# A reordered attention and mixing stage: recentring first, other places for maxima, scores, shares and mixing products

**Profile.** The page is one execution under the profiler, slowest core; times in us unless marked ns, Lnnn a source line. Parts: engine busy times, 40 slices in busy tenths (PEclk is TensorE's granted clock), DMA queues, the critical chain, the costliest instruction groups (busy, mean ns, idle before and its releaser), DMA issues. The chain is left out here.

```text
span 2380.0 us, 34649 instructions
## 1 busy us (share of the span) xinstructions
PE 2239.7 (94%) x11190; PEld 1815.5 (76%) x11190; DVE 1543.0 (65%) x3824; ACT 1069.2 (45%) x2275; POOL 1012.8 (43%) x1124
## 2 busy tenths in 40 slices
PE   6898898999999999999997987999999999999998
PEld 5554676888888888877785765888888888888886
DVE  6777565777777777756565464656565666666665
ACT  2456333545554454535353331545454545454444
POOL 5430714444445363767663010625353434434341
PEclk9899999999999999999998998999999999999999
DMA  9500573010101111020201282010101010101000
GB/s 347 203 1 10 211 269 117 10 62 9 62 19 52 32 39 45 26 68 20 70 6 54 118 319 79 18 54 26 62 9 62 9 62 9 62 9 62 27 32 32
DMA packets 74168, 165.26 MB, mean 69 GB/s; under 512 B 4721, under 2 KB 38897, under 8 KB 67442
## 3 DMA queue, kind: packets, MB, share of 16 engines
q1 hardware_dynamic: 73650, 162.95, 19.5%
q10 hardware_dynamic: 432, 1.32, 0.1%
HBM read 113.40 MB, written 72.61 MB: 78 GB/s over the span
## 5 line engine op out<-in xcount | busy, mean ns | idle before, releaser
L1776 DVE TENSOR_TENSOR pT<-psum,pT 128x512 fp32r<-128x512 f32 x576 | 386.8, 688 | 258.1 <-ACT pT L1824 255.8
L1676 POOL TENSOR_TENSOR probs_even<-probs_even,rinv 128x1024 f32<-128x1024 f32 (+2 forms) x192 | 241.1, 1257 | 572.3 <-DVE rinv L1767 572.2
L1824 ACT ACTIVATE pT<-psum 128x512 fp32r<-128x512 f32 x576 | 329.2, 596 | 307.8 <-PE psum L1885 307.7
L1762 DVE CUSTOM_DVE_ANT_0 psum<-psum,causal 128x256 f32<-128x256 f32 (+7 forms) x512 | 385.6, 767 | 35.6 <-PE psum L97 31.8
L1815 ACT ACTIVATE probs_even<-psum,nmax 128x1024 f32<-128x1024 f32 (+3 forms) x256 | 204.5, 799 | 247.0 <-DVE nmax L1762 243.6
L1676 POOL TENSOR_TENSOR probs_odd<-probs_odd,rinv 128x896 f32<-128x896 f32 (+2 forms) x192 | 198.6, 1042 | 246.9 <-DVE rinv L1767 246.9
L95 PE MATMUL psum<-keys,q 128*128 128x512 f32 (+3 forms) x768 | 265.5, 346 | 3.7 <-DVE q L1717 2.8
L97 PE MATMUL psum<-keys,q 128*128 128x512 f32 (+3 forms) x768 | 262.1, 341 | 0.0
L96 PE MATMUL psum<-keys,q 128*128 128x512 f32 (+3 forms) x768 | 261.8, 341 | 0.0
L95 PE MATMUL psum<-pT,vals 128*128 128x512 f32 x576 | 256.3, 445 | 4.2 <-DVE pT L1776 0.4
L1815 ACT ACTIVATE probs_odd<-psum,nmax 128x896 f32<-128x896 f32 (+3 forms) x256 | 176.7, 691 | 148.1 <-DVE nmax L1762 145.2
(11 more groups left out here) (299 smaller groups left out, 4441.0 us busy)
## 6 DMA issues: line engine op xcount, KB each, us to landing
k_parts<-kv_out SPq DMA_DIRECT2D x32, 512.0 KB, 4.5
wq<-wq_copy SPq DMA_DIRECT2D x16, 1024.0 KB, 4.8
wo<-wo_copy SPq DMA_DIRECT2D x16, 1024.0 KB, 4.8
v_parts<-kv_out SPq DMA_DIRECT2D x32, 512.0 KB, 4.0
keys<-k_parts SPq DMA_DIRECT2D x32, 512.0 KB, 4.5
vals<-v_parts SPq DMA_DIRECT2D x64, 256.0 KB, 3.0
acc<-in_x SPq DMA_DIRECT2D x4, 1024.0 KB, 12.1
xn_later<-xn SPq DMA_DIRECT2D x1, 2048.0 KB, 14.3
```

Of the source, the lines that this page charges most:

```text
L1676: pool.tensor_tensor(p, p, rinv[:, u, h:h + 1].to_broadcast([P, (TB - u) * P]), ALU.mult).then_inc(p_ok, 1)
L1762: dve.tensor_tensor_reduce(out=row, in0=row, in1=causal[:, S - n:S], scale=-1.0, scalar=-2 * MASKED, op0=ALU.add, op1=ALU.min, accum_out=n ...
L1776: dve.tensor_tensor(pT[:, n % PT_SLOTS, 1, :], bank[T_BANK + n % 2], f32(pT[:, n % PT_SLOTS, 0, :]), ALU.subtract).then_inc(t_lo, 1)
L1824: act.activation(pT[:, n % PT_SLOTS, 0, :], bank[T_BANK + n % 2], ACT.Copy).then_inc(t_hi, 1)
```

**Timings so far.**

| what | us |
|---|---|
| median of three runs | 2381.04 (2376.98 to 2386.32) |
| profiled execution, its time | 2381.8 |
| profiled execution, its span | 2380.0 |
| the stage that is changed, from the trace | about 84 to 238 |
| first and last sum of the Sinkhorn halves in it | 85.8 and 190.7 |
| the four copies of the branch input (L725) begin | 112.35, 141.74, 170.62, 200.86 |
| PE and DVE busy in 135 to 163 | 25.72 and 19.97 of 28.00 |
| PE and DVE busy in 213 to 238 | 21.55 and 21.32 of 25.00 |
| DVE idle until the last unit's first head product (215.56) | 10.76 |

**Computes.**

```python
q, k, v = qkv[:, :, 0], qkv[:, :, 1], qkv[:, :, 2]
attn = softmax(einsum('bqd,bkd->bqk', q, k) * scale)
out = einsum('bqk,bkd->bqd', attn, v) @ Wo + bo

H_res = sinkhorn_log(H_res_logits)          # 4x4 per token, 50 iterations
H_pre, H_post = softmax(H_pre_logits), softmax(H_post_logits)
H_res = (1.0 - g) * I + g * H_res
x_pre = einsum('btnc,btn->btc', x_streams, H_pre)
y = x_pre @ W_branch
x_mixed = einsum('btij,btjc->btic', H_res, x_streams)
y_distributed = einsum('btc,btn->btnc', y, H_post)
x = x + attention + x_mixed + y_distributed
```

**Patch.** The recentring of the Sinkhorn kernel (logarithms, sum, exponential) comes before the first half of the stage, not after 18; one loop of 68 halves follows. The first two maxima come before the loop, the next two after halves 1 and 3, the others every five halves. Each tile's shares follow its exponential. The first scores of the next unit come before the head products of the last one, and the branch input stands between the two pairs of head products. The last unit's head products go to four banks, and DVE adds them after its mixing. ScalarE's first four mixing products are placed among the last unit's copies, with eight slots of their own. The high parts of five weights are copied at other places.

```diff
-        FIRST_MAX, PER_UNIT = 3, 17
-        BY_ACT, SHARE_SLOTS = range(TB - 3, TB), UQ
-        CHUNKS = (SINKHORN_ITERS - SINKHORN_CHUNK - EARLY_HALVES // 2, SINKHORN_CHUNK)
+        FIRST_MAX, PER_UNIT, HALVES = 7, 20, 2 * SINKHORN_ITERS - EARLY_HALVES
+        BY_ACT, SHARE_SLOTS = range(TB - 3, TB), 8
+        slots = placed(nc, "slots", XT, [P, SHARE_SLOTS, NS, D])
+        def out_bank(t):
+            return bank[(7, 6, 0, 1)[t % UQ] if t >= NT - UQ else 7 - t % 2][:]
...
         @block.vector
-            between = {0: [(weights_max, 0)], 2: [(weights, 0)], 5: [(gates, 0)], 9: [(later_head, 0)]}
-            for t in range(NT):
-                at = FIRST_MAX + PER_UNIT * (t // UQ)
-                k = t % UQ
-                between.setdefault(at + 4 * k, []).append((maximum, t))
-                between.setdefault(at + 4 * k + 3, []).append((invert, t))
-                between.setdefault(at + PER_UNIT + (14 if t // UQ < UNITS - 1 else 5) + k, []).append((add_heads, t))
+            between = {0: [(weights, 0)], 1: [(maximum, 2)], 3: [(maximum, 3)], 4: [(gates, 0)], 5: [(later_head, 0)],
+                       6: [(invert, t) for t in range(UQ)]}
+            for t in range(UQ, NT):
+                at = FIRST_MAX + PER_UNIT * (t // UQ - 1) + 5 * (t % UQ)
+                between.setdefault(at, []).append((maximum, t))
+                between.setdefault(min(at + 7, HALVES - 1), []).append((invert, t))
+            for t in range(NT - UQ):
+                between.setdefault(FIRST_MAX + PER_UNIT * (t // UQ + 1) + (1, 1, 3, 4)[t % UQ], []).append((add_heads, t))
+            weights_max(0)
+            dve.wait_ge(logs_ok, 2)
+            after(dve.tensor_tensor(Z[:], Z[:], wide_rows(lrow[:]), ALU.add))
+            dve.tensor_tensor(Z[:], Z[:], wide_cols(lcol[:]), ALU.add).then_inc(z_ok, 1)
             for k in range(PARTS):
...
+                dve.memset(part_of(col, k), 1.0).then_inc(factor_ok[k], 1)
+            maximum(0)
+            maximum(1)
+            for half in range(HALVES):
...
+            for t in range(NT - UQ, NT):
+                add_heads(t)
             for n, t in enumerate(BY_ACT):
...
         @block.scalar
+            act.activation(lrow[:], row[:], ACT.Ln).then_inc(logs_ok, 1)
+            act.activation(lcol[:], col[:], ACT.Ln).then_inc(logs_ok, 1)
+            act.wait_ge(z_ok, 1)
+            act.activation(K[:], Z[:], ACT.Exp).then_inc(k_ok, 1)
...
                             act.activation(pT[:, n % PT_SLOTS, :], bank[n % 2][:], ACT.Copy).then_inc(t_ok, 1)
+                            if unit == UNITS and j % 2:
+                                product(j // 2)
...
-                        if t == 1:
-                            share(0)
-                        if t == 2:
+                        share(t)
+                        if t == UQ:
                             act.wait_ge(chain, LATER_HEAD)
...
+                        if unit == 2:
+                            if qt == 0:
+                                act.wait_ge(m.ffn_in, 16 * 5)
+                            weight_high(wf_h[:, qt, :], wf_l[:, qt, :])
+                            if qt:
+                                high, low = m.right[0][qt - 1]
+                                weight_high(high[:], low[:])
...
-            act.wait_ge(part_mm, (NS + 1) * len(BY_ACT))
-            high, low = m.right[0][-1]
-            act.activation(high[:], f32(low[:]), ACT.Copy).then_inc(m.ffn_hi, 1)
+            for e in range(TB // 2, (NS + 1) * len(BY_ACT)):
+                product(e)
+                if e == SHARE_SLOTS:
+                    weight_high(dn_h[:], dn_l[:])
 
         @block.tensor
+                if unit + 1 < UNITS:
+                    scores(UQ * unit + UQ)
                 if unit:
                     pe.wait_ge(o_ok, unit)
...
+                    head_out(UQ * unit - UQ)
+                    head_out(UQ * unit - UQ + 1)
                 if unit < UNITS:
                     branch_in(unit)
+                if unit:
+                    head_out(UQ * unit - UQ + 2)
+                    head_out(UQ * unit - UQ + 3)
```

More of the change, by code:

```diff
@@ L543, in layer0_mix @@
         part_ok, part_mm, added = sem("b_part"), sem("b_partmm"), sem("b_added")
-        RW_MAX, RW_DONE, GATE, LATER_HEAD = 2, 5, 8, 13
+        RW_MAX, RW_DONE, GATE, LATER_HEAD = 2, 6, 9, 14
         TURNS, WEIGHS = ((0, 1, 2), (3, 4), (5, 6), (7,)), ((0,), (1, 2), (3, 4), (5, 6, 7))
-        FIRST_MAX, PER_UNIT = 3, 17
-        BY_ACT, SHARE_SLOTS = range(TB - 3, TB), UQ
-        CHUNKS = (SINKHORN_ITERS - SINKHORN_CHUNK - EARLY_HALVES // 2, SINKHORN_CHUNK)
+        FIRST_MAX, PER_UNIT, HALVES = 7, 20, 2 * SINKHORN_ITERS - EARLY_HALVES
[3 more added lines that the diff above has]
+            return bank[(7, 6, 0, 1)[t % UQ] if t >= NT - UQ else 7 - t % 2][:]
         block = ctx.enter_context(nc.Block())
@@ L573, in _ @@
         def _(pool):
[L574 to L583, removed]
+            pool.wait_ge(k_ok, 1)
+            with pool.Fori(0, HALVES // 2) as it:
+                for half in range(2):
+                    for k in range(PARTS):
+                        factor = wide_rows(part_of(row, k)) if half else wide_cols(part_of(col, k))
+                        pool.wait_ge(factor_ok[k], it * 2 + (1 + half))
+                        pool.tensor_tensor(part_of(T, k), part_of(K, k), factor, ALU.mult).then_inc(scaled[k], 1)
         @block.vector
@@ L638, in add_heads @@
                 dve.wait_ge(p_inv, t + 1)
-                dve.scalar_tensor_tensor(out=x1[:, t, :], in0=bank[7 - t % 2][:], scalar=rinv[:, t:t + 1], in1=x1[:, t, :],
+                dve.scalar_tensor_tensor(out=x1[:, t, :], in0=out_bank(t), scalar=rinv[:, t:t + 1], in1=x1[:, t, :],
                                          op0=ALU.mult, op1=ALU.add).then_inc(x1_ok, 1)
-            between = {0: [(weights_max, 0)], 2: [(weights, 0)], 5: [(gates, 0)], 9: [(later_head, 0)]}
-            for t in range(NT):
-                at = FIRST_MAX + PER_UNIT * (t // UQ)
-                k = t % UQ
-                between.setdefault(at + 4 * k, []).append((maximum, t))
-                between.setdefault(at + 4 * k + 3, []).append((invert, t))
-                between.setdefault(at + PER_UNIT + (14 if t // UQ < UNITS - 1 else 5) + k, []).append((add_heads, t))
@@ L650, in _ @@
-            for k in range(PARTS):
[L651 to L669, removed]
-                for k in range(PARTS):
-                    dve.wait_ge(factor_ok[k], before + part + 1 + 2 * count)
-                if part == 0:
-                    dve.sem_inc(factors, 1)
@@ new lines, in _ @@
+            weights_max(0)
+            dve.wait_ge(logs_ok, 2)
+            after(dve.tensor_tensor(Z[:], Z[:], wide_rows(lrow[:]), ALU.add))
+            dve.tensor_tensor(Z[:], Z[:], wide_cols(lcol[:]), ALU.add).then_inc(z_ok, 1)
+            for k in range(PARTS):
+                dve.memset(part_of(col, k), 1.0).then_inc(factor_ok[k], 1)
+            maximum(0)
+            maximum(1)
+            for half in range(HALVES):
+                for k in range(PARTS):
+                    by = turned_part(part_of(T, k)) if half % 2 else part_of(T, k)
+                    dve.wait_ge(scaled[k], half + 1)
+                    dve.tensor_reduce(part_of(sm, k), by, AX.X, ALU.add).then_inc(summed[k], 1)
+                    dve.wait_ge(summed[k], half + 1)
+                    dve.reciprocal(part_of(col if half % 2 else row, k), part_of(sm, k)).then_inc(factor_ok[k], 1)
+                for step, t in between.pop(half, ()):
+                    step(t)
@@ L674, in _ @@
+            for k in range(PARTS):
+                dve.wait_ge(factor_ok[k], 1 + HALVES)
             ours = T[:, 0:TB]
@@ L681, in _ @@
             dve.wait_ge(mix_ok, 1)
-            mixes, at = 0, 2 * sum(CHUNKS)
+            mixes, at = 0, HALVES
             ready = {t: (x1_ok, t + 1) for t in range(TB)}
@@ L708, in _, with share @@
         def _(act):
+            act.activation(lrow[:], row[:], ACT.Ln).then_inc(logs_ok, 1)
+            act.activation(lcol[:], col[:], ACT.Ln).then_inc(logs_ok, 1)
+            act.wait_ge(z_ok, 1)
+            act.activation(K[:], Z[:], ACT.Exp).then_inc(k_ok, 1)
+            act.wait_ge(chain, RW_MAX)
+            act.activation(rw[:], rw[:], ACT.Exp).then_inc(rw_exp, 1)
             act.wait_ge(gate_in, 16)
             act.activation(gate[:, 1:2], gate[:, 0:1], ACT.Exp, scale=-1.0).then_inc(gate_ok, 1)
[L711 to L721, removed]
+            def share(t):
+                if t == 0:
+                    act.wait_ge(chain, RW_DONE)
+                if t >= UQ:
+                    act.wait_ge(xp_mm, t // UQ)
+                for j in range(NS):
+                    act.activation(shares[:, t % UQ, j, :], xn[:, t, j * D:(j + 1) * D], ACT.Copy,
+                                   scale=rw[:, t, 0, j:j + 1]).then_inc(xp_ok, 1)
             def turn_xp(n):
@@ L729, in take_y, with product, weight_high @@
```

(43 more changed lines are left out.)

**Forecast.** No engine full: an attention unit, about 29 us, loops through PE, DVE and ACT, with Sinkhorn halves in DVE's gaps. Savings 5 + 3.5 + 0.6 + 1.2 - 1 = 9.3 us give 2371.5 us, range 2361 to 2380.

**Outcome.** The edit hardly moved the run time (-0.32%).

| | before | after |
|---|---|---|
| median | 2381.85 us (2376.98 to 2386.32, 20 runs) | 2375.14 us (2367.13 to 2379.31, 20 runs) |
| ratio, 95% interval | | 0.9968 (0.9959 to 0.9976) |
| profiled execution, its span | 2380.0 us | 2373.9 us |
| first scores of the stage / first statistics of the next | 84.86 / 238.07 | 85.58 / 234.18 |
| branch-input copies, counted from the first scores | 27.5, 56.9, 85.8, 116.0 | 22.0, 51.1, 81.9, 112.7 |

The first statistics are DVE's first operation of the next stage; the branch-input copies are ScalarE's, one for each unit. One execution of all those named here was slow, 4292.72 us in the last experiment, and the ratios leave it out.

A forecast was written before the change was run, and what follows sets the result against it.

The forecast's parts named there:

- The likeliest class (within 0.5%): Whole kernel: time within 0.5% of before, chance 0.57, against 0.37 for faster by over 0.5% and 0.06 for slower.
- the recentring that leaves the unit's end: Start of the stage: recentring, about 3.3 us in mid-chain, leaves the first unit's end; first branch input at about 107.5, 5 us saved.
- About 1 us a unit, 1.5 with the weight copies: 3.5 us saved: Three later units: shares spread behind the exponentials mostly take the share block and ACT's idle time off the path.
- The last exponential was to come about 2 us later: Later units: five halves instead of four between maxima give 5.4 us a tile, not 4.3; next scores hide part.
- The block of shares at 133.03: Later units, on ACT: this 4.8 us block mostly leaves the path, as shares are spread behind the exponentials.
- The tail: Stage's end: PE's own, 16.7 us from 219.13 until ACT's last wait ends; ScalarE's early products cannot shorten it.
- 0.6 us from head products that no longer wait for DVE: Last unit: the head products stop waiting for DVE, 0.6 us saved.
- 1.2 us from the copy of dn_h: Last unit: the copy of dn_h leaves the stage's end, 1.2 us saved.
- 1 us for ScalarE's early products: Last unit: ScalarE's early mixing products cost the turned copies about 1 us and cannot shorten the tail.
- The way to the other side: Last unit: Sinkhorn chain comes after its first turns, ScalarE holds turned copies; some 15 us lost, about 2387 us; slower 0.06.
- Later stages see nothing but an earlier start: Stages after the changed one: they only start earlier and are otherwise unaffected; no separate term in the sum.

The follow-up runs named there:

- the last experiment: The changed kernel with the recentring put back into the Sinkhorn loop after 8 halves: 2374.72 us, ratio to the kernel before 0.9977 (0.9967 to 0.9987).

**Why the prediction was right on the time, and where a step of it failed.**

The forecast was 2371.5 us, faster by 9.3 us; measured were 2375.14 us, faster by 7.6 us (5.7 to 9.8). The likeliest class (within 0.5%) and the range, 2361 to 2380 us, hold it. That the total came so near is in part luck: the changed stage gained 4.6 us in the traces and not 9.3, and the other 3.0 us of the measured gain lie outside it or in the scatter.

- **Main cause of the gain: the first unit's maxima are taken as soon as its scores stand.** Its last exponential came at 107.96 us and with the logarithms behind it held ScalarE, and with it the first branch-input copy, until 112.35. Now the exponential comes at 101.28, and the copy waits only for TensorE. It stands 22.0 us behind the stage's first scores in place of 27.5. Forecast were 5 us from this, measured 5.5 (107.58 us against the forecast 107.5, but the stage itself began 0.7 us later). The prediction named the recentring that leaves the unit's end, and not the early maxima. The recentring alone brings nothing: moved first on the kernel before, it puts that exponential off to 111.30 us, and the kernel takes 2381.63 us. Put back after 8 halves in the changed kernel, it leaves the copy 23.1 us behind the first scores, so 4.4 of the 5.5 us stay without it. (That kernel took 2374.72 us: its order lost 2.3 us up to the second unit's copy of the weighed values, and its clock, full behind the first idle gap, gave 2.6 back.) The maxima were not run alone. The shares that now follow each exponential did not bring it by the rows: they end at 103.65 us, where the block of sixteen ended at 102.94, and right behind the second exponential of the changed kernel that block would end at about 101 us (96.16 + 4.77, an estimate).
- **The step that failed: "About 1 us a unit, 1.5 with the weight copies: 3.5 us saved".** The three distances between branch-input copies went from 29.4, 28.9 and 30.2 us (the prediction took the last for 28.9 too) to 29.1, 30.8 and 30.7: 2.1 us lost. The sum had no term for TensorE's clock. TensorE idles 2.07, 2.35 and 3.79 us before the head products, where before it idled 1.52, 1.59 and 1.53, and its granted clock then falls from 1.00 (the full level, 2.4 GHz) to 0.75, 0.72 and 0.50 over the first of them; 0.50 is the low level of 1.2 GHz throughout. Two head products and the branch input took 7.06, 7.06 and 7.97 us; at full clock, with the gaps filled, they take 5.4 us. That is 22.1 - 16.2 = 5.9 us.
- **How that is shown.** With products that nobody reads in these idle gaps, nothing else changed, the clock stays at 1.00 and the distances are 27.5, 29.2 and 28.2 us: 5.8 us less than in the changed kernel and 3.7 less than before the change, next to the 3.5 of the forecast. The stage is 4.9 us shorter. The kernel's median is 2369.56 us, 5.6 us less, but by the ratios (0.9958, 0.9941 to 0.9974, against 0.9968, 0.9959 to 0.9976) the gain in time is not settled. With the weighed values copied ahead of the last exponential the gap itself goes, and the kernel takes 2367.62 us, 7.5 us less, with an interval that lies below that of the changed kernel (0.9920 to 0.9953); the stage is then 141.0 us in place of 148.6. The Trainium skill, "TensorE: Matmul & The Clock Gate", section "Part 1: The HAM clock gate", says that the array is gated to half its clock when it has been idle; the trace agrees, with 0.50 at 189.5 to 193.7 us behind the 3.79 us wait.
- **Sizes inside that step.** The last exponential was to come about 2 us later for the fifth half between maxima. By the prediction's own rows a tile costs DVE 5 x 0.8 + 1.1 = 5.1 us and not 5.4; in the trace the last maxima of the second unit stood 5.6 us apart, but the exponential came 18.9, 19.6 and 19.6 us behind the unit's first copy, where it had come 19.1, 18.6 and 19.8. What came 1.0, 3.3 and 1.0 us later is the copy of the weighed values, behind a share and, in the third unit, two weight copies. The block of shares at 133.03 was to leave the path and was hardly on it: TensorE waited 0.16 and 0.21 us for it behind the head products, and the third time not at all. What did shorten the units is TensorE's order, with the next scores in its idle gap and only two head products ahead of the branch input: from the copy of the weighed values to the branch-input copy it is 6.2 us at full clock, in place of 9.2 to 9.4.
- **The tail.** Forecast were 0.6 us from head products that no longer wait for DVE and 1.2 us from the copy of dn_h, less 1 us for ScalarE's early products: 0.8 us. From the last branch-input copy to the next stage 37.2 us became 36.0 (1.3 us gained, before rounding). The head products until the mixing products took 3.6 us in place of 4.7, a gain of 1.1 us; from DVE's last addition to the next stage it is 0.6 us in place of 1.2; 0.3 us went because DVE adds the first two sums earlier. Against that, TensorE's second pair of head products now stands between the branch input and its product with the weights, and the last unit's turned copies begin 0.8 us later. The early products cost nothing: with all of them late the copies come as before, and the time is 2375.28 us. TensorE's run of mixing products is 16.7 us in both kernels, as said.
- **The way to the other side**, ScalarE holding the last unit's copies until a late Sinkhorn loop yields the mixing weights, did not come: the loop ended at 191.7 us, well ahead of the last unit's first mixing product at 202.68. No run shows the 15 us that it was to cost.
- **"Later stages see nothing but an earlier start" is open.** In the profiled executions the stage began 0.7 us later, was 4.6 us shorter, and from the first statistics on it took 2141.9 us (before) and 2139.7 (changed). In the six experiments that rest took 2139.0 to 2141.7 us; the two kernels with the old order lie at 2141.7 and 2141.9, the others between 2139.0 and 2141.3. One execution of each cannot tell a cause from scatter, and none was sought.

**What to carry to other kernels.**

When a wait is taken off a join, look at what else ends there and at what the move puts off: the recentring and the last exponential ended the first unit together, and moving the recentring alone made that exponential 3.3 us later, so that nothing changed. When work is put ahead of a copy that TensorE waits for, price the gap twice, once for the wait and once for the clock of what follows it. Here the three gaps were 3.6 us longer than before the change, and the clock took 5.9 us. An in-order engine should do the copy that feeds the busiest engine before work that can still wait; that was worth 7.5 us here. And when two kernels are to differ by a few microseconds, look at the clock in each gap before a run is called equal: one kernel here lost 2.3 us by its order and got 2.6 back from the clock.

**What the runs showed of the hardware.**

The clock falls behind short waits. The head products waited for the copy of the weighed values at the end of the second, third and fourth unit, and the first two of them (four matmuls) then ran as follows:

| wait before (us) | four matmuls (us) | kernel |
|---|---|---|
| 0.38, 0.64, 0.38 | 1.98, 1.98, 1.98 | changed, unread products in the idle gaps |
| 0.19, 0.94, 1.90 | 1.98, 1.98, 3.01 | changed, maxima 4 halves apart |
| 2.07, 2.35, 3.79 | 2.76, 2.87, 3.78 | changed |
| 2.08, 2.36, 3.79 | 2.81, 2.93, 3.78 | changed, ScalarE's mixing products all late |
| 2.06, 2.35, 3.77 | 1.98, 3.41, 2.51 | changed, recentring after 8 halves |

A wait of 2.06 us left the clock at 1.00 in one kernel, and one of 1.90 us was followed by a clock of 0.67 in another:

```profile
183.00:187.00 4.00, 3.49 (x8) 1.85 (x9) 3.61 (x19) 0.46 (x1) 2.63 (x9) 0.67 0.00 0
```

So the length of one wait does not decide it alone. The kernel before had 1.52, 1.59 and 1.53 us in these places and full clock each time; with the recentring moved first alone the first of these waits was 2.35 us, and the clock from 132.0 to 138.2 us, over the four head products behind it, was 0.72.

A change of ScalarE's function set cost its table load and nothing more: 1.28 us, with the next function in the following hundredth of a microsecond. Timeline of ACT after:

```profile
87.21 1.28 ACT L709 ACT_TABLE_LOAD   x1
88.50 0.31 ACT L709 ACTIVATE sk_k<-sk_z 128x128 f32<-128x128 f32 x1
```

The Trainium skill, "ScalarE: Activation LUTs", section "What ACT_TABLE_LOAD costs", gives about 1283 ns for the load, which these rows confirm, and about 2.66 us for a whole switch with a drain, which they do not show: the operation before the load ended at 87.19 us and the one behind it began at 88.50.
